# A recommender tower on one core: orders of three engines redrawn, ten row sums moved from VectorE to ScalarE

## What was changed

VectorE's, ScalarE's and TensorE's lists get a new order. Tiles 0 and 1 no longer get their second and third chunk together but one tile at a time, in matmuls of 128 columns, and 13 turns replace 11. The last products of every tile's first chunk stand ahead of the fifth group's row sums; the late tiles' second chunk stands ahead of tile 1's second. Ten columns of row sums (one field of the sixth group) are done by ScalarE, one instruction a column. The two semaphores of early and late products and two others become one, `pairs_made`. There are 71 `fill` matmuls where there were 63, six of them behind the first layer-1 matmul. The last steps of tile 3 are mixed with `finish`.

```diff
+SHARED = (5, 1)
+        def own_fields(g, h):
+            return fields_of(g, h)[1:] if (g, h) == SHARED else fields_of(g, h)
...
+            def act_rows(c0, c1):
+                f = fields_of(*SHARED)[0]
+                act.wait_ge(parts_zeroed, 1)
+                act.wait_ge(table_in[SHARED[0]][SHARED[1]], 16)
+                for c in range(c0, c1):
+                    x = table[:, (col0[f] + c) * D:(col0[f] + c + 1) * D]
+                    i = nc.scalar.activation(x, x, ACT.Copy, accum_out=parts[:, f, c:c + 1])
+                i.then_inc(act_rows_summed, 1)
...
# ScalarE's list
-            sum_big(1, 0, 1)
-            make_mask(7)
-            copy_turned(0, z_t[:, 0, :], B)
-            sum_big(1, 1, 4)
-            copy_sums(4)
-            copy_turned(1, z_t[:, 1, 0:2 * P], 2 * P)
-            copy_turned(2, z_t[:, 2, 0:2 * P], 2 * P)
-            copy_sums(5)
+            copy_turned(0, z_t[:, 0, :], B)
+            make_mask(7)
+            act_rows(0, 10)
+            copy_turned(1, z_t[:, 1, 0:P], P)
+            copy_sums(4)
+            copy_turned(2, z_t[:, 2, 0:P], P)
+            sum_big(1, 0, 1)
+            copy_sums(5)
+            sum_big(1, 1, len(STEPS))
...
# VectorE's list, with the new functions
+            def big_front(t):
+                dve.wait_ge(big_summed[t], 1)
+                dve.wait_ge(s_copied, FRONT)
+                outer(slice(t, t + 1), early["big", "front"], NS, NBIG, 0, groups[FRONT][0]).then_inc(pairs_made, 1)
+            def bigs_among(t):
+                dve.wait_ge(big_summed[t], 1)
+                outer(slice(t, t + 1), early["mid"], NS + FIVE, NBIG - FIVE, NS, FIVE)
+                diagonals(slice(t, t + 1), early, ("fives",), NS, FIVE, 2).then_inc(pairs_made, 1)
+            def early_group(g, t0=0, t1=2):
+                f0, n = groups[g]
+                tiles = slice(t0, t1)
+                for t in range(t0, t1):
+                    dve.wait_ge(big_summed[t], 1)
+                cross(tiles, early, g)
+                if g in WITHIN:
+                    within(tiles, early, *WITHIN[g])
+                outer(tiles, early["big", g], NS, NBIG, f0, n).then_inc(pairs_made, 1)
...
             cross(ALL, early, 2)
+            cross(ALL, early, 3)
+            within(ALL, early, 0, FRONT).then_inc(pairs_made, 1)
             sum_rows(4, 0)
-            cross(ALL, early, 3)
-            within(ALL, early, 0, FRONT).then_inc(early_rows, 1)
             sum_rows(4, 1)
             split_mid(4)
+            bigs_among(0)
             split_low(4)
             sum_rows(5, 0)
+            big_front(0)
             mask_picked(4)
             sum_rows(5, 1)
             split_mid(5)
-            dve.wait_ge(big_summed[0], 1)
-            dve.wait_ge(big_summed[1], 1)
-            outer(EARLY, early["big", "front"], NS, NBIG, 0, groups[FRONT][0]).then_inc(early_rows, 1)
+            early_group(4, 0, 1)
             split_low(5)
-            outer(EARLY, early["mid"], NS + FIVE, NBIG - FIVE, NS, FIVE)
-            diagonals(EARLY, early, ("fives",), NS, FIVE, 2)
-            cross(EARLY, early, 4)
-            big_early(4).then_inc(early_rows, 1)
+            late_group(4)
             mask_picked(5)
+            late_group(5)
             sum_rows(6, 0)
-            cross(LATE, late, 4)
+            big_front(1)
             sum_rows(6, 1)
-            cross(LATE, late, 5)
-            within(LATE, late, 4, 6).then_inc(late_rows, 1)
+            bigs_among(1)
             split_mid(6)
-            cross(EARLY, early, 5)
-            within(EARLY, early, 4, 6)
-            big_early(5).then_inc(early_rows, 1)
+            early_group(4, 1, 2)
             split_low(6)
+            early_group(5)
...
# TensorE's list
             turn(0, [(t, 0) for t in range(TILES)])
             pe.wait_ge(onehot_made, halves(NG))
             fill(3, low[NB1 - 1])
-            layer1_front(0, 1)
+            layer1_front(0, 2)
             pick(4)
-            layer1_front(1, 2)
+            layer1_front(2, 3)
+            pe.wait_ge(pairs_made, 3)
+            turn(1, [(0, 1)])
             add_up(4)
-            layer1_front(2, NB1)
-            pe.wait_ge(early_rows, 2)
-            turn(1, [(0, 1), (1, 1)])
+            layer1_front(3, 4)
+            layer1_chunk(1, False, 0, 0, 1, 2)
+            layer1_chunk(1, False, 1, 0, 1, 2)
+            fill(2)
+            pe.wait_ge(pairs_made, 4)
+            turn(2, [(0, 2)])
             pick(5)
-            layer1_early(1, 0, 2)
-            pe.wait_ge(early_rows, 3)
-            turn(2, [(0, 2), (1, 2)])
-            layer1_early(1, 1, 2)
+            layer1_chunk(2, False, 0, 0, 1, 3)
+            layer1_chunk(2, False, 1, 0, 1, 3)
             add_up(5)
-            layer1_early(2, 0, 3)
-            layer1_early(2, 1, 3)
-            pe.wait_ge(late_rows, 1)
+            fill(3)
+            pe.wait_ge(pairs_made, 6)
             turn(3, [(2, 1), (3, 1)])
-            pe.wait_ge(early_rows, 4)
-            turn(4, [(0, 3), (1, 3)])
+            fill(1)
+            layer1_chunk(1, True, 0, 2, 4, 4)
+            pe.wait_ge(pairs_made, 7)
+            turn(4, [(1, 1)])
+            layer1_chunk(1, True, 1, 2, 4, 4)
+            layer1_chunk(1, False, 0, 1, 2, 5)
+            pe.wait_ge(pairs_made, 9)
+            turn(5, [(1, 2)])
+            layer1_chunk(1, False, 1, 1, 2, 5)
             pick(6)
+            layer1_chunk(2, False, 0, 1, 2, 6)
+            pe.wait_ge(pairs_made, 10)
+            turn(6, [(0, 3), (1, 3)])
+            layer1_chunk(2, False, 1, 1, 2, 6)
             add_up(6)
             pick(7)
...
```

More of the change, by code:

```diff
@@ L161, in build @@
         col_spread, mask_made = sem("col_spread"), sem("mask_made")
+        act_rows_summed = sem("act_rows_summed")
         rows_summed, rest_made, parts_made = sem("rows_summed"), sem("rest_made"), sem("parts_made")
@@ L165, in build @@
         step_summed = sem("step_summed")
-        dense_copied, early_rows, late_rows = sem("dense_copied"), sem("early_rows"), sem("late_rows")
-        third_rows, last_rows = sem("third_rows"), sem("last_rows")
+        dense_copied, pairs_made = sem("dense_copied"), sem("pairs_made")
         turned, z_copied = sem("turned"), sem("z_copied")
@@ L193, in build @@
             reduces.append((reduces[-1] if reduces else 0)
-                           + sum(len(runs(fields_of(g, h))) for h in (0, 1)))
+                           + sum(len(runs(own_fields(g, h))) for h in (0, 1)))
         def slot(c, is_late):
@@ L321, in _ @@
             onehots(1)
-            onehots(2)
+            make_onehot(2, 0)
             make_mask(0)
-            onehots(3)
+            make_onehot(2, 1)
             make_mask(1)
+            make_onehot(3, 0)
+            make_mask(2)
+            make_onehot(3, 1)
             copy_sums(0)
-            make_mask(2)
+            make_mask(3)
+            make_onehot(4, 0)
             copy_dense()
-            onehots(4)
+            make_onehot(4, 1)
+            copy_sums(1)
             make_onehot(5, 0)
-            copy_sums(1)
+            make_mask(4)
@@ L332, in _ @@
             make_onehot(5, 1)
+            make_mask(5)
             make_onehot(6, 0)
-            make_mask(3)
+            copy_sums(2)
             make_onehot(6, 1)
-            make_mask(4)
-            copy_sums(2)
             make_onehot(7, 0)
-            make_mask(5)
             copy_sums(3)
             make_mask(6)
-            sum_big(1, 0, 1)
-            make_mask(7)
-            copy_turned(0, z_t[:, 0, :], B)
-            sum_big(1, 1, 4)
-            copy_sums(4)
-            copy_turned(1, z_t[:, 1, 0:2 * P], 2 * P)
@@ L348, in _ @@
-            copy_turned(2, z_t[:, 2, 0:2 * P], 2 * P)
+            copy_turned(0, z_t[:, 0, :], B)
[4 more added lines that the diff above has]
+            copy_turned(2, z_t[:, 2, 0:P], P)
+            sum_big(1, 0, 1)
             copy_sums(5)
+            sum_big(1, 1, len(STEPS))
             copy_turned(3, z_t[:, 1, 2 * P:B], 2 * P)
-            copy_turned(4, z_t[:, 3, 0:2 * P], 2 * P)
+            copy_turned(4, z_t[:, 1, P:2 * P], P)
@@ L352, in _ @@
+            copy_turned(5, z_t[:, 2, P:2 * P], P)
             copy_sums(6)
-            copy_turned(5, z_t[:, 2, 2 * P:B], 2 * P)
+            copy_turned(6, z_t[:, 3, 0:2 * P], 2 * P)
             copy_sums(7)
[L355 to L367, removed]
+            copy_turned(7, z_t[:, 4, 0:2 * P], 2 * P)
+            copy_turned(8, z_t[:, 2, 2 * P:B], 2 * P)
+            copy_turned(9, z_t[:, 5, 0:2 * P], 2 * P)
+            relu1(0, 0, 0, 2 * P)
+            relu1(0, 1, 0, 2 * P)
+            copy_tile(10, 2, 3, 6)
+            relu1(0, 2, 0, 2 * P)
@@ L369, in _ @@
+            relu1(0, 3, 0, 2 * P)
+            relu1(1, 0, 2 * P, 3 * P)
+            relu1(1, 1, 2 * P, 3 * P)
+            relu1(1, 2, 2 * P, 3 * P)
+            relu1(1, 3, 2 * P, 3 * P)
+            copy_tile(11, 3, 3, 5)
+            copy_tile(12, 3, 5, 6)
```

(197 more changed lines are left out.)

## The program it belongs to

```python
# 39 fields, 512 samples; tables of 1000/1250 rows (29 fields) and 12500/125000 rows (10 fields), 64 wide, f32
e = jnp.stack([tbl_0[ids[:, 0]], ..., tbl_38[ids[:, 38]]], axis=1)   # (512, 39, 64)
s = jnp.sum(e, axis=-1)                                              # (512, 39)
z = s[:, _ROW] * s[:, _COL]          # _ROW, _COL = triu_indices(39, k=1): 741 pairs
h = jnp.concatenate([z, dense_ctx], axis=1)                          # (512, 757)
h = jnp.maximum(h @ W_top1 + b_top1, 0.0)                            # 512 wide
h = jnp.maximum(h @ W_top2 + b_top2, 0.0)                            # 256 wide
y = h @ W_top3                                                       # (512, 1)
```

## Where the time went without the edit

| | |
|---|---|
| time, median of 3 runs | 68.93 us (68.85 to 69.03) |
| time of the profiled execution | 69.45 us |
| its span | 67.5 us |
| TensorE matmuls, busy | 61.5 us (91%), of it 19.4 us `fill` |
| VectorE, busy | 42.1 us (62%) |
| ScalarE, busy | 32.2 us (48%) |
| GpSimd, busy | 39.5 us (59%) |
| granted TensorE clock | 0.999 |

### One profiled run, no edit

How to read it: one execution, slowest core, us unless ns; L and a number is a source line. 1 busy time by engine, 2 the same in 40 slices (tenths; PEclk the granted TensorE clock), 3 DMA queues, 4 the chain that set the end, 5 groups by cost and what they waited for, 6 DMA issues and landing times. The chain is left out here.

```text
span 67.5 us, 1038 instructions
## 1 busy us (share of the span) xinstructions
PE 61.5 (91%) x330; PEld 34.2 (51%) x330; DVE 42.1 (62%) x119; ACT 32.2 (48%) x76; POOL 39.5 (59%) x46
## 2 busy tenths in 40 slices
PE   3998799999999999919998989999999999999960
PEld 1322122322233233504327846678888998996930
DVE  1002598899999469990999999838963054321320
ACT  0703999989999765495211212113255642010600
POOL 6078778678688688687687788687688600000000
PEclk9999999999999999999999999999999999999999
DMA  0989999999999999999999992111101010000000
GB/s 0 210 279 349 363 391 420 387 376 389 374 395 398 380 374 385 393 377 374 358 384 375 361 298 60 19 33 35 19 19 39 19 19 0 0 0 0 0 0 1
DMA packets 6762, 14.60 MB, mean 216 GB/s; under 512 B 1891, under 2 KB 2534, under 8 KB 6758
## 3 DMA queue, kind: packets, MB, share of 16 engines
q1 hardware_dynamic: 5046, 13.21, 53.6%
q0 software_dynamic: 1280, 1.31, 7.1%
q10 hardware_dynamic: 432, 0.03, 0.4%
HBM read 14.55 MB, written 0.00 MB: 216 GB/s over the span
## 5 line engine op out<-in xcount | busy, mean ns | idle before, releaser
L257 POOL DMA_INDIRECT rows_b<-in_big_table,idx x40 | 38.4, 959 | 13.6 <-issue 11.9
L656 PE MATMUL bank<-z_t,w_s 128*128 128x256 f32 (+2 forms) x112 | 24.0, 357 | 1.7 <-ACT z_t L303 1.7
L406 DVE TENSOR_REDUCE parts<-table 128x20 f32<-128x1280 f32 (+2 forms) x15 | 20.2, 1347 | 2.6 <-DMA table<-in_small_tables 2.5
L617 PE MATMUL bank<-filler 128*128 128x512 bf16 x63 | 19.4, 421 | 1.1 <-DVE filler L371 1.1
L656 PEld LDWEIGHTS bank<-z_t,w_s 128*128 128x128 f32 x112 | 16.9, 190 | 4.7 <-issue 3.6
L271 ACT ACTIVATE onehot<-bank 128x1024 bf16<-128x1024 f32 (+1 forms) x15 | 14.0, 1015 | 2.8 <-PE bank L601 2.8
L617 PEld LDWEIGHTS bank<-filler 128*128 128x128 bf16 x63 | 5.0, 104 | 8.8 <-issue 6.2
L303 ACT COPY z_t<-bank 128x256 f32<-128x256 f32 (+1 forms) x8 | 3.2, 395 | 9.6 <-PE bank L652 9.6
L710 PE MATMUL bank<-w_s,h 128*128 128x256 f32 x32 | 7.6, 381 | 0.0
L430 DVE TENSOR_TENSOR masked<-bank,col_mask 128x512 bf16<-128x512 f32 (+1 forms) x8 | 5.5, 686 | 3.2 <-PE bank L628 1.6
L443 DVE TENSOR_TENSOR z<-s 128x128 f32<-128x128 f32 (+11 forms) x23 | 6.0, 273 | 1.8 <-ACT s L285 1.6
(11 more groups left out here) (34 smaller groups left out, 30.9 us busy)
## 6 DMA issues: line engine op xcount, KB each, us to landing
table<-in_small_tables SPq DMA_DIRECT2D x9, 640.0 KB, 13.0
w_s<-in_w SPq DMA_DIRECT2D x11, 256.0 KB, 14.3
table<-in_small_tables SPq DMA_DIRECT2D x5, 512.0 KB, 7.5
rows_b<-in_big_table,idx POOLq DMA_INDIRECT x40, 5.5
w_s<-in_w SPq DMA_DIRECT2D x1, 512.0 KB
ids_s<-in_ids_rep SPq DMA_DIRECT2D x3, 128.0 KB, 6.7
table<-in_small_tables SPq DMA_DIRECT2D x1, 320.0 KB, 16.8
tail<-in_tail_rows SPq DMA_DIRECT2D x1, 256.0 KB, 12.3
```

Source lines behind the costliest of these rows:

```text
L257: nc.gpsimd.indirect_dma_start(rows_b[:, t, f, :], None, big_tables[f], bass.IndirectOffsetOnAxis(ap=idx[:, i:i + 1], axis=0)).then_inc(ga ...
L406: nc.vector.tensor_reduce(parts[:, f:f + n, 0:c], src, AX.X, ALU.add).then_inc(rows_summed, 1)
L617: nc.tensor.matmul(into[:, :], filler[:, :], filler[:, :].unsqueeze(1).broadcast_to([P, B // P, P]), start=True, stop=True)
L656: w = nc.tensor.matmul(low[n][:, a:b], w1_s[:, slot(c, is_late), n * P:(n + 1) * P], z_t[:, c, a:b], start=c == 0, stop=last, skip_group_c ...
```

## On the chip

New time over old: 1.027, so slower.

The changed kernel takes 70.85 us (median of 4 runs, 70.59 to 71.83), against 68.98 us for the kernel before in the same comparison. The ratio is 1.027 (95% interval 1.024 to 1.030): slower by about 1.9 us. The profiled execution took 70.99 us, its span is 69.2 us.

The account below looks back on a forecast made before the run. TensorE, running without a gap from 40.5 us, was taken to set the end. A lead of 1.6 us, less 0.6 for the later turn and about 0.35 for a mask wait, kept 0.7: 68.2 us, range 67.3 to 69.1.

Parts of the forecast that it names:

- The start of layer 1, put at 27.3 us: TensorE's first layer-1 matmul, 30.39 us before, was to start near 27.3 us through earlier first-chunk products and ScalarE's earlier copy.
- Two waits that the change was to save: TensorE's 1.45 us idling before layer 1 was to go, and most of VectorE's 1.54 us wait for the fifth pick.
- The 3 us that the prediction set out to win: Earlier start of TensorE's layer 1, about 3 us, most of which could not be kept because VectorE paces the middle.
- VectorE's fifth-group sums, put at 25.3 us: In VectorE's middle stretch, the fifth group's sums were to start at about 25.3 us as against 25.06 before.
- The new waits of VectorE, put at 1.2 us: VectorE was to wait about 1.2 us more, for the sixth group's pick and for ScalarE with its ten added row sums.
- Late tiles' second chunk done by then, a lead of 1.6 us: Before the early fourth chunk's turn TensorE does this chunk (1.7 us) and a pick (0.3), owing 0.4: 1.6 us ahead.
- put at 0.35 us, on the last mask: A wait on the last mask was to take about 0.35 us off TensorE's lead of 1.6 us.
- Halved matmuls are free: Halving a layer-1 matmul's columns on TensorE costs nothing: 32 of them, three quarters at 128 columns, took 4.41 us.
- the tail is the same work: From the third tile on the work stays the same, and the gathers' last rows stay just ahead of it.
- The way to the slower side: ScalarE's ten sums hold back copies between turns and sixth sums, VectorE falls 1 us further behind: 69.3 us; slower 0.17.

Follow-up runs that it names:

- all three mendings: Changed kernel without seven front constants and the six behind the first layer-1 matmul, seventh group's first row sum ahead of the sixth mask: 68.97 us, ratio 0.9932.

## Afterwards

### Why the prediction was wrong

The prediction was 68.2 us, between 67.3 and 69.1; measured were 70.85 us.

**The main cause.** Of the 1.9 us, 1.3 us are seven added constant matmuls (`fill`, whose results nobody reads): four ahead of TensorE's first spread (its matmuls on the bits of the samples' indices, from which ScalarE makes the one-hots), and three between the next ones. Without the seven the changed kernel took 69.55 instead of 70.85 us, without the four alone 70.0 us. They cost this only in the changed order. Added to the kernel before, the same seven left it at 68.96 us beside 69.09. The change also took five constants away between later spreads, so that ahead of layer 1 there are 65 where there were 63. The 1.3 us are thus what taking seven out of a list without idle time gives back, and not the price of a longer sum. The rest is two constants ahead of the sixth pick, worth 0.38 us in the trace without them and the four behind them, and VectorE's list, in which a row sum stood behind waits of 1.50 and 0.77 us; moving it was worth 0.44 us in the trace. With all of it mended the ratio to the kernel before was 0.993 (0.988 to 0.999).

**Why the same matmuls were free before.** The second turn of the kernel before takes products of the big tables for both early tiles, and these need the gathered rows of tile 1, which ScalarE had summed by 33.3 to 33.5 us in the three traces of that order, though the first spreads came at 5.68, 5.84 and 6.23 us. With four more constants TensorE waited 0.54 us there, with seven more not at all, and the turn stood at 34.04 and 33.98 us. In the trace without added constants there was a second cover: ScalarE stood 1.36 us for gathered rows ahead of its copy of the first turn, TensorE idled 1.45 us for that copy, and it came to the second turn only at 34.70 us, with no wait left there. The changed order takes tile 0 alone first and puts the copy ahead of those sums, and in its trace neither wait is met any more; that these two moves are what took the cover away is read from the traces, no kernel put one of them back alone. What stays is one rigid string from the first spread on: 55.42, 55.41 and 55.43 us to the last turn, in the changed kernel, with the ten row sums back on VectorE, and with four constants out, while their first spreads came at 6.39, 6.50 and 5.41 us. The Trainium skill, in "PSUM — Partial Sum Buffer", section "Engine vs sequencer instructions", says that ScalarE and VectorE work their queues strictly in order and that matmuls start and complete in program order; the traces agree, since the spread stood behind the last of 14 matmuls whose results nobody reads, at 6.39 us, while the bits that it reads had been made by 4.51 us.

**The start of layer 1, put at 27.3 us, was 29.24 us.** This is the step that failed first. It counted the new places of ScalarE's copy and of the last products, and let TensorE follow as if its list were free. TensorE had 0.36 us of idle time between the first spread and the first turn: the list itself, constants included, paced the front, and ScalarE's last one-hots waited for its spreads. The full change puts 14 constants for 10 ahead of the first spread; the prediction gave them no term in its sum. Without the seven, layer 1 started at 27.28 us in a trace whose first ten constants ran quickly (3.92 us), and at 28.03 us in the trace with all three mendings, where they took 4.45 us. So 27.3 us needed a quick front besides.

**Two waits that the change was to save, 1.45 us ahead of layer 1 and 1.54 us at the fifth pick, were those of one execution.** With four and with seven constants more in the old order layer 1 started at 29.12 and 29.67 us without the first, and the second was 0.23 and 0.22 us. The traced execution of the kernel before took 69.45 us, the median 68.93. The 3 us that the prediction set out to win on the way to layer 1 held at least 0.7 us of chance (30.39 less 29.67 us).

**VectorE's fifth-group sums, put at 25.3 us, began at 26.88 us,** for the same reason: the fourth group's sums reached it late. Without the seven constants they began at 24.99 us, and at 25.67 us with all three mendings.

**The new waits of VectorE, put at 1.2 us, were 2.27 us** (1.50 and 0.77). They were foreseen in place, for the sixth pick and sums, but not in size. The products for the early tiles' fourth chunk came at 42.4 us instead of 40.8.

**Late tiles' second chunk done by then, a lead of 1.6 us:** that work was done as foreseen, but the turn of the fourth chunk was 2.8 us later than before, not 0.6 us, which ate it: its products were 1.9 us late, and it stood another 0.9 us behind other work in TensorE's list. A wait of 0.65 us at the eighth pick came on top (put at 0.35 us, on the last mask). 2.8 less the lead of 1.6 plus 0.65 is 1.85 us, beside 1.7 us between the spans.

**Halved matmuls are free, and the tail is the same work:** both held. In the chains of both kernels 12 layer-1 matmuls of 256 columns took 2.59 us and 16 of 128 columns 1.78 us, 0.22 and 0.11 us each. Layer 2 of the first tile and everything behind it kept its distances, and with the three mendings no cost of the matmuls by tile was left to see.

**The way to the slower side** blamed ScalarE's ten sums. They were innocent: with them back on VectorE the kernel took 70.82 us, beside 70.85.

### What to carry to other kernels

In an engine that has no idle time, a filler is work like any other; count its matmuls before and after a change, place by place and not only in sum, and ask which wait each is to fill. A wait on something with its own pace, here the gathers, hides delays of everything that meets it; a reordering that removes the wait removes the cover too, and the fillers have to be fitted anew. Where the chain goes back to one event with no wait for anything of another pace between, times counted from that event make traces with different starts comparable: 55.41 to 55.43 us in three kernels here. Where it does not, they mislead: in the old order the same stretch was 54.44, 53.65 and 53.19 us, the shorter the later its start. And a wait that one trace shows may be that of one execution; before a forecast is built on saving it, a second trace is worth having.

### What the runs showed of the hardware

The first constant matmuls of an execution run at half pace, and for how long differs from run to run. TensorE in the changed kernel, by stretches (us, then busy time and instructions of PE, PEld, DVE, ACT and POOL, granted clock, DMA share, GB/s):

```profile
1.00:3.00 2.00, 1.94 (x5) 0.74 (x6) 0.13 (x2) 0.86 (x1) 0.68 (x2) 1.00 0.56 142
3.00:4.00 1.00, 1.00 (x3) 0.30 (x2) 0.00 (x0) 0.42 (x1) 0.67 (x1) 1.00 0.91 238
```

Five matmuls in 1.94 us are about 0.4 us each, and ten in 4.42 and 4.45 us 0.44 us each, against 0.22 to 0.25 us later. Half the later pace fits the lower of the clock's two levels, 1.2 of 2.4 GHz, though the granted clock is printed as 1.00 in both rows. The same 14 matmuls took 4.95, 5.40, 5.51 and 5.93 us in four traces of the changed order, and 10 of them 3.92, 4.42 and 4.45 us in three. So the four added ones cost between 0.9 us at the later pace (an estimate, 4 times 0.22 us) and 1.8 us (an estimate, 4 times the 0.44 us). The same 14 put the first spread at 5.95 to 6.92 us in the four traces, and in a kernel that hangs on the first spread this chance goes straight into the time. The Trainium skill, in "TensorE: Matmul & The Clock Gate", section "What's actually happening", says that the array's clock is at half by default and that activity releases it; the pace of the matmuls agrees, the printed clock of these rows does not show it.
